# One feature's rows loaded by SyncE for six tiles instead of five, and SyncE's first loads in another order

## The chip, the cores and the metric

The kernel runs on one core of one Trainium2 chip. The metric is the device time of one execution in microseconds, compared as the median of several runs. The engines of the core are TensorE (PE, with PEld for its weight loads), VectorE (DVE), ScalarE (ACT), GpSimd (POOL) and SyncE (SP). SyncE computes nothing; it issues DMAs. GpSimd issues the indirect DMAs that gather table rows.

## The reference

A recommendation model's tower over a batch of 2048. Each of 26 features picks one row of 128 floats from its own table; with the dense input that makes 27 vectors. All pairwise dot products (351) and the dense input go through three dense layers.

```python
e = jnp.stack([tbl_0[ids[:, 0]], ..., tbl_25[ids[:, 25]]], axis=1)      # 2048 x 26 x 128
combined = jnp.concatenate([e, r_dense_x[:, None, :]], axis=1)          # 2048 x 27 x 128
interact = jnp.einsum('bfd,bgd->bfg', combined, combined)
z = interact[:, _TRIU_I, _TRIU_J]                                       # 351 pairs
h = jnp.concatenate([z, r_dense_x], axis=1)
h = jnp.maximum(h @ W_top1 + b_top1, 0.0)                               # 479 -> 512
h = jnp.maximum(h @ W_top2 + b_top2, 0.0)                               # 512 -> 256
y = h @ W_top3                                                          # 256 -> 1
```

Tables have 1000 to 125000 rows.

## The kernel before, in words

The batch is 16 tiles of 128 samples, taken in pairs: 8 blocks ("superblocks") s = 0 to 7 with tiles t = 0 and 1, written (s, t) here. Rows of features come in three ways:

- **Lookup by matmul**, eight features with tables of 1000 rows (`ONEHOT`). The tables lie in SBUF, split in a high and a low part. VectorE builds a one-hot matrix from the ids (`build`, L908), and TensorE multiplies it with the table (`lookup_part`, L453). The ids of block s + 1 must first be spread over the partitions: `spread_ids(u, half)` is a DMA of SyncE from `ids_dram` (L333 as one DMA, L336 as two, by the block). VectorE then shifts them once per half (L900) and builds four features of the half. The lookups of block s + 1 run between the Gram products of block s: half 0 in its tile 0, half 1 in its tile 1.
- **Gather by GpSimd**, the other 18 features: one indirect DMA per feature and tile (L403), in four parts with a semaphore each: groups 0 to 2, group 3, group 4 (features 0, 3, 6, 9), group 5.
- **Row by row by SyncE**, feature 9 (`BY_ROW`) in the tiles of `BY_ROW_TILES`: 128 DMAs of 512 bytes each (L364), whose addresses SyncE first loads into its registers (L359). They are issued in batches of 16 (`load_rows`), so 8 batches make a tile; `BATCHES` says how many batches go into each slot of SyncE's program. GpSimd leaves out feature 9 in these tiles.

TensorE transposes the rows of a group into PSUM (`rows_fill(s, t, g)`, L494) and ScalarE copies them into `features` (the "drain"). Then come the Gram products (`gram`, L523), which VectorE packs into pairs, and for the previous block the three layers (L540 to L564). In the last block the layers are done tile by tile, and the fill of group 4 of tile (7,1) stands between parts of the first layer of tile (7,0).

**SyncE's program** is one queue, carried out in the order in which it is written. First the ids, the eight tables in two DMAs each, and the dense rows of block 0. Then

```python
            sp.wait_ge(ids_ready, 1)
            sp.dma_start(ids_dram, ids_rows[0:SUPER * NT, :]).then_inc(ids_stored, 16)
            sp.wait_ge(ids_stored, 16)
```

(L324 to L326), then the spread of block 1 and the weights, in an order that the change touches, and then a loop over slots (s, t) from (1,0) to (7,1): wait until tile t of the block before is drained, `load_dense` (L311), some batches of `load_rows`, and, except in block 7, `spread_ids(s + 1, t)`. `spread_ids` begins with a wait for the one-hots that still use the ids to be overwritten (`onehot_built`, L330). The first layer's weights for the pairs are loaded with 28 DMAs (`W1Z_RUNS`, L342), and five more DMAs bring the other weights (L344 to L349).

Of the kernel before, what the change touches and what calls it, by code (L numbers as in the profile page):

```python
# [22 lines left out]
def dlrm_tower(nc, dense, ids, tables, w1, b1, w2, b2, w3, out):  # L23
# [5 lines left out]
    P = 128  # L29
    B, D = dense.shape  # L30
# [7 lines left out]
    N1, N2 = w1.shape[1], w2.shape[1]  # L38
    PAIRS = F * (F - 1) // 2
# [15 lines left out]
    SLOTS = GATHERED + [NF]  # L55

    ROW_BATCH, ROW_BYTES = 16, 4 * D
    BY_ROW, BY_ROW_TILES = 9, [(2, 0), (3, 0), (4, 1), (5, 1), (7, 0)]
    BATCHES = [3, 3, 4] * 4 + [0, 0]

    def by_row(s, t, f):
        return f == BY_ROW and (s, t) in BY_ROW_TILES
# [33 lines left out]
    def first_tile(phase):  # L96
        return 0 if slot(phase, 0) < slot(phase, 1) else 1

    W1Z_RUNS = []
    row = 0  # L100
    for i in range(F - 1):
        at, left = ZAT[i // ZB] + i % ZB * ZN[i // ZB], F - 1 - i
        while left:
            n = min(left, ZK - at % ZK)
            W1Z_RUNS.append((at // ZK, at % ZK, row, n))
            at, row, left = at + n, row + n, left - n
# [24 lines left out]
    with ctx:  # L131
        def sb(name, shape, dt):
            return ctx.enter_context(nc.sbuf_tensor(name, shape, dt))
# [4 lines left out]
        def sem(name):  # L138
            return ctx.enter_context(nc.semaphore(name))
# [29 lines left out]
        w1z_raw = [h1[0:ZK, 0:2, :].rearrange("p a b -> p (a b)"), h1[0:ZK, 2:4, :].rearrange("p a b -> p (a b)"),  # L169
                   h2[0:ZK, :, :].rearrange("p a b -> p (a b)")]  # L170
# [14 lines left out]
        w1d = sb("w1d", [P, N1], fp32)  # L185
        w2_sb = sb("w2_sb", [P, N1 // P, N2], fp32)
        w3_rows = sb("w3_rows", [P, N2], fp32)
        b1_sb = sb("b1_sb", [P, N1 // P], fp32)
        b2_rows = sb("b2_rows", [P, N2], fp32)
# [24 lines left out]
        w1z_loaded = sem("w1z_loaded")  # L214
        w1z_zeroed = sem("w1z_zeroed")
        weights_loaded = sem("weights_loaded")
# [57 lines left out]
        def ids_half_of(half):  # L274
            return ids_all[0:RP, half * NL // 2:(half + 1) * NL // 2].rearrange("p g j c -> p (g j) c")
# [18 lines left out]
        def wait_drained(eng, s, name):  # L294
            bank, count = fill_of(s, name)
            eng.wait_ge(bank_drained[bank], count)
# [7 lines left out]
        @block.sync  # L304
        def _(sp):
            ids_v = ids.rearrange("(p t) f -> p t f", t=TILES)

            sp.dma_start(gather_ids[:, :, :], ids_v).then_inc(gather_ids_loaded, 16)

            def load_dense(t, tile):  # L310
                sp.dma_start(rows[:, t, DENSE_SLOT, :], dense_v[:, tile, :]).then_inc(dense_loaded[t], 16)  # L311

            for k, f in enumerate(ONEHOT):
                rows_v = tables[f].rearrange("(p k) d -> p k d", k=CH)
                if k == ROWS_PLACES:
                    sp.wait_ge(pads_zeroed[2], 1)
                elif k == NO - 1:
                    sp.wait_ge(grams_zeroed, 1)
                sp.dma_start(table_raw[k][0:RS], rows_v[0:RS]).then_inc(table_loaded[k], 16)
                sp.dma_start(table_raw[k][RS:RP], rows_v[RS:RP]).then_inc(table_loaded[k], 16)  # L320
                if k < 2:
                    load_dense(k, k)
# [5 lines that stand above are left out]
            def spread_ids(u, half):  # L328

                sp.wait_ge(onehot_built, (u - 1) * NO + (half + 1) * HALF)  # L330
                row = ids_dram[u * NT + half * HALF:u * NT + (half + 1) * HALF, :]
                if first_tile(u % RING) == 0:
                    sp.dma_start(ids_half_of(half), bass.AP(row.tensor, row.offset, [[0, RP], [SB, HALF], [1, SB]])).then_inc(ids_spread[half], 16)  # L333
                else:
                    for t in range(2):
                        sp.dma_start(ids_half_of(half)[:, :, (1 - t) * P:(2 - t) * P],  # L336
                                     bass.AP(row.tensor, row.offset + t * P, [[0, RP], [SB, HALF], [1, P]])).then_inc(ids_spread[half], 16)

            spread_ids(1, 0)
            sp.wait_ge(w1z_zeroed, 2)  # L340
            for c, at, row, n in W1Z_RUNS:
                sp.dma_start(w1z_raw[c][at:at + n, :], w1[row:row + n, :]).then_inc(w1z_loaded, 16)  # L342
            spread_ids(1, 1)
            sp.dma_start(w1d[:, :], w1[PAIRS:PAIRS + D, :]).then_inc(weights_loaded, 16)  # L344
            sp.dma_start(w2_sb[:, :, :], w2.rearrange("(c p) n -> p c n", p=P)).then_inc(weights_loaded, 16)
            sp.dma_start(w3_rows[:, :], bass.AP(w3.tensor, w3.offset, [[0, P], [1, N2]])).then_inc(weights_loaded, 16)
            sp.dma_start(b1_sb[:, :], b1.rearrange("(c p) -> p c", p=P),
                         allow_slow_non_contiguous=True).then_inc(weights_loaded, 16)
            sp.dma_start(b2_rows[:, :], bass.AP(b2.tensor, b2.offset, [[0, P], [1, N2]])).then_inc(weights_loaded, 16)  # L349

            def load_rows(batch):

                n, c = batch // (P // ROW_BATCH), batch % (P // ROW_BATCH) * ROW_BATCH
                s, t = BY_ROW_TILES[n]
                if n >= 2:
                    before, at = BY_ROW_TILES[n - 2]
                    wait_drained(sp, before, ROWT[at][ROW_GROUP])
                k = s * NT + NO
                _, places = nc.values_load_multi_w_load_instructions(  # L359
                    row_ids[k:k + 1, t, c:c + ROW_BATCH], engines=[mybir.EngineType.SP],  # L360
                    min_val=0, max_val=(tables[BY_ROW].shape[0] - 1) * ROW_BYTES,
                    skip_runtime_bounds_check_because="row numbers lie within their table")
                for j, place in enumerate(places):
                    sp.dma_start(rows_by_row[c + j:c + j + 1, n % 2, :].bitcast(u8),  # L364
                                 by_row_bytes[bass.ds(place, ROW_BYTES)].unsqueeze(0)).then_inc(rows_by_row_loaded[n % 2], 16)

            batches = iter(range(len(BY_ROW_TILES) * (P // ROW_BATCH)))
            by_row_bytes = tables[BY_ROW].rearrange("v d -> (v d)").bitcast(u8)
            sp.wait_ge(row_ids_ready, 1)
            for s in range(1, SUPER):  # L370
                for t in range(2):

                    wait_drained(sp, s - 1, ROWT[t][-1])
                    load_dense(t, s * 2 + t)
                    for batch in itertools.islice(batches, BATCHES[2 * (s - 1) + t]):
                        load_rows(batch)
                    if s < SUPER - 1:
                        spread_ids(s + 1, t)
            assert next(batches, None) is None
            sp.wait_ge(y_ready, SUPER + 1)  # L380
            sp.dma_start(out.rearrange("(p t) o -> p (t o)", t=TILES), y[:, :]).then_inc(out_stored, 16)
            sp.wait_ge(out_stored, 16)
# [706 lines left out]
```

## Time and profile before

| what | value |
|---|---|
| median of 3 runs | 391.38 us (389.79 to 392.91) |
| the profiled execution | 390.72 us |
| its span, first to last instruction | 388.6 us |
| mean granted TensorE clock | 0.996 |
| busy: PE, PEld, DVE, ACT, POOL | 364.7, 348.1, 211.0, 241.0, 275.8 us |

The span is that of one execution recorded by the profiler; the 2.12 us between it and the execution's time lie around it. Busy times count instructions of computation and, on POOL, the gathers; DMA issues of SyncE are not in a busy time and are read from its own queue (SPq).

### The profile page before, as it was taken

What the parts mean: (1) busy time and instruction counts of PE and PEld (TensorE: products, weight loads), DVE (VectorE), ACT (ScalarE), POOL (GpSimd) and SP (SyncE); (2) the same over time, 40 slices, a digit from 0 to 9 for tenths busy, and PEclk for the clock granted to TensorE, in tenths of its full rate; (3) what the DMA queues carried; (4) which work ended last, traced back from release to release, by engine and by line L of the source; (5) the groups of instructions that cost most, each with busy time, mean ns of one, the idle gap of its engine ahead of it and who ended that gap; (6) DMA issues with size and microseconds to landing.
All of it is one profiled execution on the core that took longest, in us unless ns stands there. A gap on an engine that the chain in (4) does not pass through costs nothing. (4 is left out here: it accounts for less than half of the span.)

```text
span 388.6 us, 9370 instructions
## 1 busy us (share of the span) xinstructions
PE 364.7 (94%) x2924; PEld 348.1 (90%) x2924; DVE 211.0 (54%) x792; ACT 241.0 (62%) x713; POOL 275.8 (71%) x290
## 2 busy tenths in 40 slices
PE   3988989799999999999998999989999998999987
PEld 1978979699899999999897999979999997999885
DVE  7897566614756456453666346463564543840344
ACT  5546678545766676665765566656667666567562
POOL 5777777777777777777777777777777777777400
PEclk9999999989999999999999999999999999999999
DMA  8954612222131322213213132122314214111100
GB/s 228 264 147 110 179 55 84 57 74 71 51 89 52 89 57 63 76 51 67 79 51 91 55 83 58 57 84 55 86 55 89 57 51 94 56 48 57 41 2 1
DMA packets 23434, 30.24 MB, mean 78 GB/s; under 512 B 12722, under 2 KB 16378, under 8 KB 23385
## 3 DMA queue, kind: packets, MB, share of 16 engines
q0 software_dynamic: 9056, 18.56, 18.6%
q1 hardware_dynamic: 14329, 11.09, 10.3%
q8 instruction: 23, 0.38, 0.4%
q14 instruction: 26, 0.21, 0.2%
HBM read 29.59 MB, written 0.05 MB: 76 GB/s over the span
## 5 line engine op out<-in xcount | busy, mean ns | idle before, releaser
L403 POOL DMA_INDIRECT rows<-in_tbl,gather_ids x283 | 275.0, 972 | 88.6 <-issue 86.0
L731 ACT ACTIVATE gram_sb<-gramp 27x104 f32<-27x104 f32 x488 | 121.6, 249 | 72.5 <-PE gramp L523 67.3
L908 DVE TENSOR_SCALAR onehot<-ids_all 125x256 fp32r<-125x256 f16 x512 | 130.2, 315 | 62.9 <-PE lookp L453 58.4
L523 PE MATMUL gramp<-features 128*123 128x104 f32 x992 | 122.7, 269 | 3.3 <-ACT features L731 1.8
L523 PEld LDWEIGHTS gramp<-features 128*123 128x123 f32 x992 | 116.3, 187 | 5.4 <-issue 5.1
L453 PE MATMUL lookp<-onehot,table_hi 125*128 125x256 f32 x512 | 78.9, 295 | 2.7 <-DVE onehot L908 2.7
L453 PE MATMUL lookp<-onehot,table_lo 125*128 125x256 f32 x512 | 75.6, 291 | 0.0
L453 PEld LDWEIGHTS lookp<-onehot,table_hi 125*128 125x128 f32 x512 | 66.9, 193 | 5.8 <-DVE onehot L908 5.1
L453 PEld LDWEIGHTS lookp<-onehot,table_lo 125*128 125x128 f32 x512 | 66.0, 192 | 0.0
L919 DVE STREAM_TRANSPOSE gram_sb<-gram_sb 128x832 f32<-128x832 f32 (+2 forms) x18 | 17.1, 948 | 61.7 <-issue 44.0
L731 ACT ACTIVATE features<-fillp 128x512 f32<-128x512 f32 (+1 forms) x64 | 34.7, 547 | 8.7 <-PE fillp L494 8.2
L731 ACT ACTIVATE features<-gramp 128x512 f32<-128x512 f32 (+2 forms) x36 | 30.6, 851 | 14.7 <-PE gramp L494 10.6
L731 ACT ACTIVATE features<-lookp 128x512 f32<-128x512 f32 x32 | 26.1, 861 | 16.9 <-PE lookp L453 16.6
L494 PE MATMUL fillp<-ident,rows 128*128 128x128 f32 x176 | 30.1, 275 | 1.6 <-DMA rows<-in_tbl,gather_ids 1.2
L557 PE MATMUL mlpp<-w_sb,h 128*128 128x256 f32 x112 | 28.9, 380 | 0.0
L494 PEld LDWEIGHTS fillp<-ident,rows 128*128 128x128 f32 x176 | 21.6, 141 | 5.0 <-ACT features L731 1.5
L797 ACT ACTIVATE h<-mlpp,b_sb 128x256 f32<-128x256 f32 x28 | 11.8, 471 | 22.5 <-PE mlpp L546 22.5
L546 PE MATMUL mlpp<-zT_hi,w1z_hi 126*128 126x256 f32 x84 | 25.0, 298 | 0.0
L546 PE MATMUL mlpp<-zT_lo,w1z_hi 126*128 126x256 f32 x84 | 23.8, 283 | 0.0
L546 PE MATMUL mlpp<-zT_hi,w1z_lo 126*128 126x256 f32 x84 | 23.7, 282 | 0.0
L494 PE MATMUL gramp<-ident,rows 128*128 128x128 f32 x123 | 18.8, 274 | 5.1 <-DMA rows<-in_tbl,gather_ids 4.9
L557 PEld LDWEIGHTS mlpp<-w_sb,h 128*128 128x128 f32 x112 | 19.1, 191 | 1.4
(86 smaller groups left out, 247.8 us busy)
## 6 DMA issues: line engine op xcount, KB each, us to landing
rows_by_row<-in_tbl SPq DMA_DIRECT2D x640, 0.5 KB
rows<-in_tbl,gather_ids POOLq DMA_INDIRECT x283, 2.5
ids_all<-ids_dram SPq DMA_DIRECT2D x8, 250.0 KB
features<-in_tbl SPq DMA_DIRECT2D x4, 448.0 KB
ids_all<-ids_dram SPq DMA_DIRECT2D x12, 125.0 KB
rows<-in_r_dense_x SPq DMA_DIRECT2D x16, 64.0 KB, 4.2
rows<-in_tbl SPq DMA_DIRECT2D x2, 448.0 KB
w_sb<-in_W_top SPq DMA_DIRECT2D x1, 512.0 KB, 5.0
```

Of the source, the lines that this page charges most:

```text
L403: pool.indirect_dma_start(rows[:, t, SLOTS.index(f), :], None, tables[f], bass.IndirectOffsetOnAxis(ap=gather_ids[:, s * 2 + t, f:f + 1], ...
L453: last = pe.matmul(lookp[g % 2][:, j * SB:(j + 1) * SB], table[:, k, c, :], onehot[:, k % HOTS, c, :], start=(half == 0 and c == 0), stop= ...
L494: last = pe.transpose(fillp[bank][:, j * D:(j + 1) * D], src, ident[:, :])
L523: last = pe.matmul(bank[0:GW, q * 4 * GC:(q + 1) * 4 * GC], quad.rearrange("d j f -> d (j f)")[:, 0:GW], quad[:, :, 0:GC], start=True, sto ...
L546: last = pe.matmul(units(n), w[:, c, n * P:(n + 1) * P], zT[:, c, :], start=False, stop=(c == ZC - 1 and w is w1z_lo), skip_group_check=True)
L557: last = pe.matmul(mlpp[:, 0, t * N2:(t + 1) * N2], h1[:, c, t * P:(t + 1) * P], w2_sb[:, c, :], start=(c == 0), stop=(c == N1 // P - 1))
L731: return act.activation(o, i, ACT.Copy)
L797: last = act.activation(h1[:, n, :], mlpp[:, half, n % 2 * SB:(n % 2 + 1) * SB], ACT.Relu, bias=b1_sb[:, n:n + 1])
L908: last = dve.tensor_scalar(onehot[:, k % HOTS, c, :], ids_all[0:RP, g, j, :], float(c), None, ALU.is_equal)
L919: return dve.transpose(gramsT[:, :, :].rearrange("p g f -> p (g f)")[:, flat], grams[:, :, :].rearrange("p g q -> p (g q)")[:, flat])
```

## The change

Feature 9 is loaded row by row for six tiles, (1,1), (3,0), (4,0), (5,1), (6,1), (7,1), and no longer for (2,0), (3,0), (4,1), (5,1), (7,0). That is 48 batches in place of 40. In SyncE's program the 28 loads of the pairs' weights now come ahead of `spread_ids(1, 0)`, two batches of rows come between `spread_ids(1, 0)` and `spread_ids(1, 1)`, and the other 46 are spread over all 14 slots. `load_rows` itself is the same and only stands elsewhere.

```diff
-    BY_ROW, BY_ROW_TILES = 9, [(2, 0), (3, 0), (4, 1), (5, 1), (7, 0)]
-    BATCHES = [3, 3, 4] * 4 + [0, 0]
+    BY_ROW, BY_ROW_TILES = 9, [(1, 1), (3, 0), (4, 0), (5, 1), (6, 1), (7, 1)]
+    FIRST_BATCHES, BATCHES = 2, [3, 2, 4, 3, 3, 4, 3, 3, 4, 3, 3, 4, 3, 4]
...
-            spread_ids(1, 0)
-            sp.wait_ge(w1z_zeroed, 2)
-            for c, at, row, n in W1Z_RUNS:
-                sp.dma_start(w1z_raw[c][at:at + n, :], w1[row:row + n, :]).then_inc(w1z_loaded, 16)
-            spread_ids(1, 1)
-            sp.dma_start(w1d[:, :], w1[PAIRS:PAIRS + D, :]).then_inc(weights_loaded, 16)
...
+            sp.wait_ge(w1z_zeroed, 2)
+            for c, at, row, n in W1Z_RUNS:
+                sp.dma_start(w1z_raw[c][at:at + n, :], w1[row:row + n, :]).then_inc(w1z_loaded, 16)
+            spread_ids(1, 0)
             batches = iter(range(len(BY_ROW_TILES) * (P // ROW_BATCH)))
             by_row_bytes = tables[BY_ROW].rearrange("v d -> (v d)").bitcast(u8)
             sp.wait_ge(row_ids_ready, 1)
+            for batch in itertools.islice(batches, FIRST_BATCHES):
+                load_rows(batch)
+            spread_ids(1, 1)
+            sp.dma_start(w1d[:, :], w1[PAIRS:PAIRS + D, :]).then_inc(weights_loaded, 16)
...
```

How it stands in the built program, on SyncE's queue. The first place is its start, behind the last table load. `ids_dram` is the copy of the ids in HBM, `ids_all` their spread form, and `h` the buffer into which the pairs' weights are loaded. Before:

```order
L320 DMA gram_sb<-in_tbl 13x1024
L325 DMA ids_dram<-ids_rows 72x256 [waits ids_ready]
L336 DMA ids_all<-ids_dram 125x4x128 [waits onehot_built,ids_stored]
L336 DMA ids_all<-ids_dram 125x4x128
L342 DMA h<-in_W_top 26x512 [waits w1z_zeroed]
L342 DMA h<-in_W_top 25x512
```

And in the changed kernel:

```order
L320 DMA gram_sb<-in_tbl 13x1024
L325 DMA ids_dram<-ids_rows 72x256 [waits ids_ready]
L357 DMA h<-in_W_top 26x512 [waits w1z_zeroed,ids_stored]
L357 DMA h<-in_W_top 25x512
L357 DMA h<-in_W_top 24x512
```

The weight loads have moved ahead of the spread, and the wait for `ids_stored` now stands before the first of them.

The second place is the end of the weight loads, up to the first slot. Before:

```order
L342 DMA h<-in_W_top 1x512
L336 DMA ids_all<-ids_dram 125x4x128 [waits onehot_built]
L336 DMA ids_all<-ids_dram 125x4x128
L344 DMA w1d<-in_W_top 128x512
L345 DMA w_sb<-in_W_top 128x4x256
L346 DMA w_rows<-in_W_top 128x256
L347 DMA b_sb<-in_b_top 128x4x1
L349 DMA b_rows<-in_b_top 128x256
L311 DMA rows<-in_r_dense_x 128x128 [waits bank_drained0,row_ids_ready]
```

And in the changed kernel:

```order
L357 DMA h<-in_W_top 1x512
L336 DMA ids_all<-ids_dram 125x4x128 [waits onehot_built]
L336 DMA ids_all<-ids_dram 125x4x128
L347 TENSOR_LOAD row_ids [waits row_ids_ready]
L352 DMA rows_by_row<-in_tbl 1x512 x16
L347 TENSOR_LOAD row_ids
L352 DMA rows_by_row<-in_tbl 1x512 x16
L336 DMA ids_all<-ids_dram 125x4x128 [waits onehot_built]
L336 DMA ids_all<-ids_dram 125x4x128
L365 DMA w1d<-in_W_top 128x512
L366 DMA w_sb<-in_W_top 128x4x256
```

Two batches of rows and both halves of the first spread now stand between the pairs' weights and the other weights.

The third place is the end of the queue, from the last spread on. Before:

```order
L364 DMA rows_by_row<-in_tbl 1x512 x16
L336 DMA ids_all<-ids_dram 125x4x128 [waits onehot_built]
L336 DMA ids_all<-ids_dram 125x4x128
L311 DMA rows<-in_r_dense_x 128x128 [waits bank_drained0] x2
L381 DMA out_y<-y 128x16 [waits y_ready]
```

And in the changed kernel, from the dense load of slot (7,1) on:

```order
L311 DMA rows<-in_r_dense_x 128x128 [waits bank_drained0]
L347 TENSOR_LOAD row_ids [waits bank_drained2]
L352 DMA rows_by_row<-in_tbl 1x512 x16
L347 TENSOR_LOAD row_ids [waits bank_drained2]
L352 DMA rows_by_row<-in_tbl 1x512 x16
L347 TENSOR_LOAD row_ids [waits bank_drained2]
L352 DMA rows_by_row<-in_tbl 1x512 x16
L347 TENSOR_LOAD row_ids [waits bank_drained2]
L352 DMA rows_by_row<-in_tbl 1x512 x16
L383 DMA out_y<-y 128x16 [waits y_ready]
```

Three batches in slot (7,0) and these four in slot (7,1) now stand behind the last spread, where none stood.

## Rows read from the trace of the kernel before

**Rows 1.** The page's group: line, engine, count; busy, mean ns; idle before, releaser.

```profile
L403 POOL DMA_INDIRECT rows<-in_tbl,gather_ids x283 | 275.0, 972 | 88.6 <-issue 86.0
```

**Rows 2.** PE's timeline: start us, us, work, count, [idle before, releaser].

```profile
75.14 0.63 PE L494 MATMUL gramp<-ident,rows 128*128 128x128 f32 x4 [2.08 <-DMA rows<-in_tbl,gather_ids]
76.43 0.30 PE L494 MATMUL fillp<-ident,rows 128*128 128x128 f32 x1 [0.66 <-DMA rows<-in_tbl,gather_ids]
...
256.53 0.63 PE L494 MATMUL gramp<-ident,rows 128*128 128x128 f32 x4 [1.62 <-DMA rows<-in_tbl,gather_ids]
...
329.40 0.74 PE L453 MATMUL lookp<-onehot,table_hi 125*128 125x256 f32 x4 [0.98 <-DVE onehot L908]
...
368.25 0.60 PE L494 MATMUL gramp<-ident,rows 128*128 128x128 f32 x4
```

**Rows 3.** VectorE's timeline, the shift of the ids.

```profile
34.13 0.49 DVE L900 TENSOR_SCALAR ids_all<-ids_all,minus_row 125x1024 f16<-125x1024 f16 x1
...
327.79 0.49 DVE L900 TENSOR_SCALAR ids_all<-ids_all,minus_row 125x1024 f16<-125x1024 f16 x1 [6.06 <-DMA ids_all<-ids_dram]
```

**Rows 4.** SyncE's queue, slots (2,0), (6,1) and the end.

```profile
84.68 0.37 SPq L311 DMA_DIRECT2D rows<-in_r_dense_x  x1
86.39 24.95 SPq L364 DMA_DIRECT2D rows_by_row<-in_tbl  x64
...
294.05 1.88 SPq L311 DMA_DIRECT2D rows<-in_r_dense_x  x1
297.23 24.95 SPq L364 DMA_DIRECT2D rows_by_row<-in_tbl  x64
322.23 0.95 SPq L336 DMA_DIRECT2D ids_all<-ids_dram  x2
323.22 2.37 SPq L311 DMA_DIRECT2D rows<-in_r_dense_x  x1
```

**Rows 5.** SyncE's queue, 9 to 51 us; rows x1 and x16 from narrower windows.

```profile
9.21 0.37 SPq L325 DMA_DIRECT2D ids_dram<-ids_rows  x1
22.12 1.05 SPq L336 DMA_DIRECT2D ids_all<-ids_dram  x2
23.22 2.06 SPq L342 DMA_DIRECT2D h<-in_W_top  x1
23.22 11.19 SPq L342 DMA_DIRECT2D h<-in_W_top  x28
34.45 2.28 SPq L336 DMA_DIRECT2D ids_all<-ids_dram  x2
36.78 3.53 SPq L344 DMA_DIRECT2D w1d<-in_W_top  x1
...
43.17 0.38 SPq L311 DMA_DIRECT2D rows<-in_r_dense_x  x1
44.94 5.73 SPq L364 DMA_DIRECT2D rows_by_row<-in_tbl  x16
```

**Rows 6.** Waits of SyncE's queue, 0 to 24 us: total, times, longest.

```profile
SPq L330 <- DVE onehot L908: 11.2, 1, 11.2
SPq L336 <- DMA ids_dram<-ids_rows: 1.3, 1, 1.3
```

**Rows 7.** DMA engines' busy tenths, 16 to 24 us in 40 slices of 0.2.

```profile
DMA  9999999979998999994979984686300009202339
```

**Rows 8.** DMA issues: count, KB each, median us to landing.

```profile
rows<-in_r_dense_x SPq DMA_DIRECT2D x16, 64.0 KB, 4.2
...
out_y<-y SPq DMA_DIRECT2D x1, 8.0 KB, 1.4
```

**Rows 9.** PE by windows: us, busy (x), granted clock, DMA share, GB/s.

```profile
76.00:78.00 2.00, 1.57 (x6) 0.65 0.13 34
78.00:80.00 2.00, 2.00 (x11) 0.50 0.22 66
80.00:82.00 2.00, 2.00 (x19) 1.00 0.20 57
```

More of the change, by code:

```diff
@@ L337, in spread_ids @@
                                      bass.AP(row.tensor, row.offset + t * P, [[0, RP], [SB, HALF], [1, P]])).then_inc(ids_spread[half], 16)
-            spread_ids(1, 0)
-            sp.wait_ge(w1z_zeroed, 2)
-            for c, at, row, n in W1Z_RUNS:
-                sp.dma_start(w1z_raw[c][at:at + n, :], w1[row:row + n, :]).then_inc(w1z_loaded, 16)
-            spread_ids(1, 1)
-            sp.dma_start(w1d[:, :], w1[PAIRS:PAIRS + D, :]).then_inc(weights_loaded, 16)
[L345 to L349, printed above, removed]
             def load_rows(batch):
@@ L369, in _ @@
             sp.wait_ge(row_ids_ready, 1)
+            for batch in itertools.islice(batches, FIRST_BATCHES):
+                load_rows(batch)
+            spread_ids(1, 1)
+            sp.dma_start(w1d[:, :], w1[PAIRS:PAIRS + D, :]).then_inc(weights_loaded, 16)
+            sp.dma_start(w2_sb[:, :, :], w2.rearrange("(c p) n -> p c n", p=P)).then_inc(weights_loaded, 16)
+            sp.dma_start(w3_rows[:, :], bass.AP(w3.tensor, w3.offset, [[0, P], [1, N2]])).then_inc(weights_loaded, 16)
+            sp.dma_start(b1_sb[:, :], b1.rearrange("(c p) -> p c", p=P),
+                         allow_slow_non_contiguous=True).then_inc(weights_loaded, 16)
+            sp.dma_start(b2_rows[:, :], bass.AP(b2.tensor, b2.offset, [[0, P], [1, N2]])).then_inc(weights_loaded, 16)
             for s in range(1, SUPER):
```

## The prediction

> **What bounds the kernel now.** I read the page's groups first, then the places where PE stopped, then what those waited for, and from there SyncE's own queue in order of time.
>
> GpSimd's gathers come without a pause: 283 of them, 972 ns each, and between them only 86.0 us of "issue" [rows 1]. TensorE (PE) stops for gathered rows in three even tiles, at the fill of group 4: (1,0), (4,0) and (5,0). The first stop is 2.08 us and 0.66 more for group 5, the last 1.62 [rows 2]. So from (1,0) to (5,0) GpSimd sets PE's pace, and after that PE runs by itself, with one stop more: at 329.40 it waits 0.98 us for one-hot rows [rows 2]. The cause is in VectorE's row at 327.79, which waited 6.06 us for the DMA of the ids [rows 3]. SyncE (SP) issues these ids at 322.23, straight after its last batch of rows [rows 4]. A third resource is thus full: **SyncE**. From 22.12 on its rows follow each other with gaps that register loads fill [rows 4, 5]. Its idle time before the end is the stretch from 9.58 to 22.12.
>
> **What ends that idle stretch** decides this case. The view of waits puts 11.2 us of it to the one-hot and the last 1.3 us to the DMA ids_dram<-ids_rows [rows 6]. In the code the wait for `ids_stored` (L326) stands ahead of the wait for the one-hot (L330). A queue meets its waits in that order, so what held SP until 22.12 was the store of the ids; the 11.2 us are a label. The store was issued at 9.21, behind 16 table loads on the same queue; the DMA engines are nine tenths busy until 20.8, and idle only from 21.8 [rows 7]. **The change leaves L326 where it is and puts the W1 loads behind it**: in the order of the changed kernel their first row waits for `ids_stored`. So they start at 22.12, not at 9.6, and nothing of the idle stretch is filled.
>
> **SyncE's queue, step by step.** Up to `load_dense` of slot (1,0), which starts at 43.17 before [rows 5]:
> - 28 W1 loads. Before 11.19 us, 2.06 of it the first one's, behind the spread; the other 27 take 0.34 each [rows 5]. Now first in line: 28 x 0.34 = 9.5, from 22.12 to 31.6.
> - spread_ids(1, 0): 1.05 at 22.12, but 2.28 for the other half behind the 28 W1 loads at 34.45 [rows 5]. This half now stands behind them: 2.3 (1.05 is the low end), to 33.9.
> - Two batches. One is 5.73 for 16 rows [rows 5]; four are 24.95 [rows 4], so 0.68 lies between two; from `load_dense` (43.17 + 0.37) to the first row at 44.94 pass 1.4. 1.4 + 2 x 5.73 + 0.68 = 13.5, to 47.4.
> - spread_ids(1, 1) and the five weights: 34.45 to 43.17 before, 8.7 us. In this 2.28 + 3.53 is backlog of the two DMAs [rows 5], where a spread behind plain rows and the load after it take 0.95 + 2.37 [rows 4]; so 6.2 is the low end. I take 7.5: `load_dense` (1,0) starts at 54.9, 11.7 later than before (9.2 to 12.9 by the ends).
>
> From (1,0) to the start of (7,0) before has 40 batches, after 39 (48, less 2 ahead and 7 behind). One less gives back 5.73 + 0.68 = 6.4. So every slot from (2,0) on begins 11.7 - 6.4 = **5.3 us later**, and `load_dense` (7,0) moves from 323.22 [rows 4] to 328.5. Slot (7,0): four batches after such a spread took 294.05 to 322.18, 28.1 us [rows 4]; three are 21.7, to 350.2. Slot (7,1): four after a single-DMA spread took 84.68 to 111.34, 26.7 us [rows 4], so the last row is issued at 376.9. No view shows when one row lands. The nearest are the 8 KB store of y with 1.4 us and the 64 KB dense tile with 4.2 us [rows 8]; half a KB is nearer to the first: **378.3** (377 to 381.1).
>
> By the Trainium skill, "DMA: Bandwidth & Descriptors", section "Issuing engines are not separate DMA queues", starting DMAs on another engine saves only sequencer time, usually small beside the transfer. By that rule the eight added batches would cost next to nothing; here a row of 512 bytes holds SP for 0.36 us [rows 5], and the trace decides against it.
>
> **What it costs the others.** The early lateness is covered. VectorE takes the first spread's ids at 34.13 [rows 3]; they would land some 5.6 us after 31.6 (as 322.23 to 327.79 [rows 3, 4]), or up to 2 later, so PE is late by 0 to 3.5 us. The 2.74 us that PE waits at (1,0) [rows 2] take most of that, the later stops the rest. The weights are first used after (1,0)'s fills begin, at 70, and are issued by 55. GpSimd issues one gather less, 1.25 us. But at (5,0), the last tile where PE waits for it, the tiles by row so far are three before and three after: that floor stays. At the last fill of group 4 (368.25) PE has no wait for a gather [rows 2], so the earlier end of the gathers is worth 0. If the stop of 1.62 at (5,0) went too, PE would only come earlier to what follows.
>
> Two places late in the run are not covered.
> - The ids for (7,1) land 5.3 later, and PE was already waiting for them: its lookup at 329.40 becomes 334.7.
> - The fill of group 4 of (7,1) is now by row. PE was there at 368.25 [rows 2], would be there at 373.6 (375 with the clock, below), and waits for SP's last row until 378.3. That is **10.05 us later than before**, and contains the 5.3.
>
> Behind it stands the tail, 368.25 to 388.6. The stop also costs clock: after the 2.74 us at (1,0), TensorE was granted 0.65 in 76 to 78 and 0.50 in 78 to 80, the level of 1.2 GHz, and 1.00 in 80 to 82 [rows 9]: 2 x 0.35 + 2 x 0.5 = 1.7 us of work lost. The new stop, 3 to 5 us, is longer than that one: I add 1.7 (0 is the other end). The same at 335 is covered by the later stop.
>
> **Sum.** Span 388.6 + 10.05 + 1.7 = 400.35. The profiled execution is 390.72, 2.12 more than its span, so 402.5. The median of the three runs is 391.38, 0.7 above the profiled one; I leave that in the range.
>
> **Rivals.**
> - *It does what it says* (not slower). If L326 was passed early and the one-hot alone held SP, the W1 loads fill 9.6 to 20.8, slot (1,0) begins at 22.12 + 1.05 + 13.5 + 8.7 = 45.4, and the slots from (2,0) on 2.2 - 6.4 = 4.2 us before their old time. The stop at 329 goes, but the last row lands at 378.3 - 9.5 = 368.8, 0.55 after PE wanted it: 391.3, and 389.0 if it lands sooner and the stop's time is kept. It decides at the start of the first W1 load, 10 or 22. For it speaks the label of 11.2 us; against it the order in the code and the 1.3 us that ended the wait. Chance 0.05.
>  By the Trainium skill, "DMA: Bandwidth & Descriptors", section "Anatomy of one DMA" (a fit for DMAs that GpSimd issues), 36 KB take 2.0 us and a little: by that the store would be over at 11.3, and this rival would hold.
> - *Only the ids are late.* If SP's last two slots take over 3 us less than their rows before, its rows are there before PE, and only the 5.3 stays: 396.0, with the clock 397.7. Against it: the pitch of the batches hardly varied. 0.07.
> - *More than that.* Row loads stall behind the spread, the slots slip further, or the half clock lasts longer: 407 to 410. 0.06.
> - The forecast: 0.82.
>
> **How the numbers follow.** 9.2 in place of 11.7 and no loss of clock give 398.3; 12.9 and a landing of 4.2 us give 406.5. That all fall to one side is unlikely: 398 to 406 holds about 8 in 10. A measurement here can tell about 1%, 3.9 us, from no change; all but the first rival lie beyond it.
>
> **What would show it.** After: the first W1 load at 22.1; `load_dense` (1,0) at 53 to 56; SP's last row at about 377; VectorE waiting some 11 us for ids until 333; PE waiting for rows_by_row at its last group 4 until about 378, and half clock behind it. If the W1 loads begin near 10, the whole sum is wrong. If PE's last fill of group 4 starts near 374 with no wait, the batches were cheaper than I say.

## The result and the profile after

The changed kernel takes 400.82 us (median of 5 runs, 398.66 to 403.06), the kernel before 392.2 (389.79 to 394.88). The ratio is 1.0234 with a 95% interval of 1.0187 to 1.0282: slower, by 8.6 us of the medians; the lower end of the interval stands just under 2%. The forecast was 402.5, within 398 to 406; its own ratio, 402.5 / 390.72 = 1.030, lies above the interval. The profiled execution is the fastest of the five, 398.66 us with a span of 396.8, 8.2 more than the 388.6 before. The forecast of 402.5 was summed from a profiled execution, and is 3.8 too high against this one.

SyncE's queue, start us and us of issue. These rows answer to [rows 5]:

```profile
9.05 0.36 SPq L325 DMA_DIRECT2D ids_dram<-ids_rows  x1
22.28 10.52 SPq L357 DMA_DIRECT2D h<-in_W_top  x28
32.85 1.20 SPq L336 DMA_DIRECT2D ids_all<-ids_dram  x2
35.46 14.21 SPq L352 DMA_DIRECT2D rows_by_row<-in_tbl  x32
49.72 0.91 SPq L336 DMA_DIRECT2D ids_all<-ids_dram  x2
50.67 1.90 SPq L365 DMA_DIRECT2D w1d<-in_W_top  x1
...
54.91 0.43 SPq L311 DMA_DIRECT2D rows<-in_r_dense_x  x1
```

The idle stretch is still there, 9.4 to 22.3. The weight loads begin when the store of the ids is over, and the view of SyncE's waits now puts the whole stretch to it:

```profile
SPq L357 <- DMA ids_dram<-ids_rows: 12.8, 1, 12.8
```

So the 11.2 us under the one-hot's name in [rows 6] were the same wait. `load_dense` of slot (1,0) starts at 54.91, 11.7 later than before.

The end of the same queue, to hold against [rows 4]:

```profile
301.60 25.06 SPq L352 DMA_DIRECT2D rows_by_row<-in_tbl  x64
326.71 0.99 SPq L336 DMA_DIRECT2D ids_all<-ids_dram  x2
327.74 1.63 SPq L311 DMA_DIRECT2D rows<-in_r_dense_x  x1
330.66 18.49 SPq L352 DMA_DIRECT2D rows_by_row<-in_tbl  x48
349.20 0.37 SPq L311 DMA_DIRECT2D rows<-in_r_dense_x  x1
350.87 24.87 SPq L352 DMA_DIRECT2D rows_by_row<-in_tbl  x64
```

The last spread is issued at 326.71 in place of 322.23, 4.5 later, and the seven batches behind it end at 375.74. What follows is in the timelines of VectorE and PE, against [rows 3] and [rows 2]:

```profile
331.80 0.55 DVE L902 TENSOR_SCALAR ids_all<-ids_all,minus_row 125x1024 f16<-125x1024 f16 x1 [7.78 <-DMA ids_all<-ids_dram]
```

```profile
41.45 2.15 PE L455 MATMUL lookp<-onehot,table_hi 125*128 125x256 f32 x8 [2.77 <-DVE onehot L910]
...
302.77 0.30 PE L496 MATMUL fillp<-ident,rows 128*128 128x128 f32 x1 [1.99 <-DMA rows<-in_tbl,gather_ids]
...
333.39 0.73 PE L455 MATMUL lookp<-onehot,table_hi 125*128 125x256 f32 x4 [2.69 <-DVE onehot L910]
...
373.96 0.49 PE L496 MATMUL gramp<-ident,rows 128*128 128x128 f32 x3
376.74 0.33 PE L496 MATMUL gramp<-ident,rows_by_row 128*128 128x128 f32 x1 [2.29 <-DMA rows_by_row<-in_tbl]
```

PE makes three long stops for SyncE: 2.77 us for the first ids, 2.69 for the last ids, 2.29 for the last row. The first stop is covered: at (1,0) PE has no wait for gathers any more. The last one sets the end. The three gathered features of the group go ahead at 373.96; the fourth, by row, starts at 376.74 where it would have started at 368.57 before (368.25 and three of 0.11). That is 8.2 us, the whole difference of the spans. PE itself comes to this group 5.7 us later than before (373.96 against 368.25): 4.0 at the lookup behind the late ids (333.39 against 329.40) and 1.7 by the half clock that follows. TensorE's clock, by windows as in [rows 9], around the second and the third stop:

```profile
334.00:336.00 2.00, 1.60 (x11) 0.77 0.11 34
336.00:338.00 2.00, 2.00 (x11) 0.50 0.23 66
338.00:340.00 2.00, 2.00 (x18) 0.88 0.14 38
374.00:376.00 2.00, 0.45 (x5) 1.00 0.01 2
376.00:378.00 2.00, 1.26 (x11) 1.00 0.00 1
378.00:380.00 2.00, 1.88 (x18) 1.00 0.03 8
```

Half clock comes behind the second stop (2 x (0.23 + 0.50 + 0.12) = 1.7 us of work), where the third one covers it, and not behind the third.

### The profile page after: what moved, and what is told of

Its sections match the earlier page's. It is cut to its first block and busy times, and to the rows that moved or that the text cites. A ratio compares the mean times of both kernels' runs of the same rounds, so it can differ in the third digit from the quotient of the medians.

```text
span 396.8 us, 9632 instructions
## 1 busy us (share of the span) xinstructions
PE 367.2 (93%) x2924; PEld 349.9 (88%) x2924; DVE 211.2 (53%) x792; ACT 240.7 (61%) x713; POOL 275.2 (69%) x289
## 5 line engine op out<-in xcount | busy, mean ns | idle before, releaser
L525 PE MATMUL gramp<-features 128*123 128x104 f32 x992 | 124.3, 271 | 3.3 <-ACT features L733 1.8
L525 PEld LDWEIGHTS gramp<-features 128*123 128x123 f32 x992 | 118.0, 190 | 5.3 <-issue 5.1
L455 PE MATMUL lookp<-onehot,table_hi 125*128 125x256 f32 x512 | 79.7, 297 | 7.6 <-DVE onehot L910 7.5
L455 PEld LDWEIGHTS lookp<-onehot,table_hi 125*128 125x128 f32 x512 | 67.3, 193 | 11.2 <-DVE onehot L910 10.6
L455 PE MATMUL lookp<-onehot,table_lo 125*128 125x256 f32 x512 | 76.4, 293 | 0.0
L455 PEld LDWEIGHTS lookp<-onehot,table_lo 125*128 125x128 f32 x512 | 66.9, 194 | 0.0
L733 ACT ACTIVATE features<-gramp 128x512 f32<-128x512 f32 (+2 forms) x36 | 30.5, 848 | 13.9 <-PE gramp L496 9.6
L799 ACT ACTIVATE h<-mlpp,b_sb 128x256 f32<-128x256 f32 x28 | 11.8, 471 | 22.4 <-PE mlpp L548 22.4
L902 DVE TENSOR_SCALAR ids_all<-ids_all,minus_row 125x1024 f16<-125x1024 f16 x14 | 7.1, 504 | 31.8 <-DMA ids_all<-ids_dram 31.8
```

Source lines behind the costliest of these rows:

```text
L455: last = pe.matmul(lookp[g % 2][:, j * SB:(j + 1) * SB], table[:, k, c, :], onehot[:, k % HOTS, c, :], start=(half == 0 and c == 0), stop= ...
L525: last = pe.matmul(bank[0:GW, q * 4 * GC:(q + 1) * 4 * GC], quad.rearrange("d j f -> d (j f)")[:, 0:GW], quad[:, :, 0:GC], start=True, sto ...
L733: return act.activation(o, i, ACT.Copy)
L799: last = act.activation(h1[:, n, :], mlpp[:, half, n % 2 * SB:(n % 2 + 1) * SB], ACT.Relu, bias=b1_sb[:, n:n + 1])
L902: dve.tensor_scalar(numbers, numbers, minus_row[0:RP, :], None, ALU.add).then_inc(ids_shifted, 1)
```

## The experiments

All ratios are to the kernel before on the same chip, with 95% intervals. The medians before were 392.20 us beside the change, 392.55 beside the order alone, the tiles alone, the moved wait and the last tile gathered, 391.61 beside the last two of the table and 392.75 beside the others. Spans and waits are of one profiled execution each, and these differ among themselves: where the wait for `ids_stored` stands at its old place, SyncE comes out of it at 22.1 to 25.4 us. Without a note, only SyncE's program or the tables of tiles and batches are edited, and line numbers of the kernels differ by up to three.

| kernel | median us | ratio | interval |
|---|---|---|---|
| the change | 400.82 | 1.0234 | 1.0187 to 1.0282 |
| wait moved behind the weight loads | 399.65 | 1.0117 | 1.0051 to 1.0184 |
| last tile gathered | 390.99 | 0.9953 | 0.9914 to 0.9991 |
| order alone | 393.34 | 0.9998 | 0.9951 to 1.0045 |
| tiles alone | 403.04 | 1.0213 | 1.0148 to 1.0277 |
| last rows loaded, not used | 398.35 | 1.0143 | 1.0081 to 1.0205 |
| every spread ahead of its rows | 404.73 | 1.0313 | 1.0248 to 1.0379 |
| store of the ids by ScalarE | 399.44 | one run, no ratio | |
| the old start, five tiles, every spread ahead | 404.14 | 1.0292 | 1.0233 to 1.0350 |
| before, only the last spread ahead | 389.92 | 0.9936 | 0.9906 to 0.9966 |
| the same with five other tiles | 391.93 | 1.0002 | 0.9976 to 1.0029 |

**1. Which half of the change costs: the order or the tiles?** The order alone: tiles and batches of before, the weight loads ahead of the first spread.

```diff
-    BY_ROW, BY_ROW_TILES = 9, [(1, 1), (3, 0), (4, 0), (5, 1), (6, 1), (7, 1)]
-    FIRST_BATCHES, BATCHES = 2, [3, 2, 4, 3, 3, 4, 3, 3, 4, 3, 3, 4, 3, 4]
+    BY_ROW, BY_ROW_TILES = 9, [(2, 0), (3, 0), (4, 1), (5, 1), (7, 0)]
+    FIRST_BATCHES, BATCHES = 0, [3, 3, 4] * 4 + [0, 0]
```

> The order alone: weight loads ahead of spread_ids(1, 0), but tiles and batches of the kernel before, none ahead. My theory: the weight loads start at 22.3 as there, only the first spread is late by 10 us; PE waits 2.8 us for it near 41 and has it back at (1,0), load_dense (1,0) near 43, ratio 0.997 to 1.003. Rival (the order itself costs, through the late first ids): ratio 1.005 to 1.01.

Ratio 0.9998. PE waits 4.10 us for the late first ids, more than I expected, and has them back at (1,0), where its wait for gathers is gone; `load_dense` (1,0) is at 44.5. Within its interval of half a per cent the order neither gains nor costs.

The tiles alone, with SyncE's old order:

```diff
-    BY_ROW, BY_ROW_TILES = 9, [(2, 0), (3, 0), (4, 1), (5, 1), (7, 0)]
-    BATCHES = [3, 3, 4] * 4 + [0, 0]
+    BY_ROW, BY_ROW_TILES = 9, [(1, 1), (3, 0), (4, 0), (5, 1), (6, 1), (7, 1)]
+    BATCHES = [3, 4, 4, 3, 3, 4, 3, 3, 4, 3, 3, 4, 3, 4]
```

> The tiles alone: SyncE's order of before, six tiles by row, 48 batches over the slots (3, 4, 4, 3, 3, 4, 3, 3, 4, 3, 3, 4, 3, 4). My theory: from slot (2,0) on SyncE is some 1.7 us later than in the changed kernel, last row issued near 377.5, ratio to before 1.022 to 1.030. Rival (it is the new order that made the changed kernel slow): ratio near 1.00.

Ratio 1.0213, where 1.022 to 1.030 was expected: the tiles are the whole loss. The last row is issued by 380.0, and PE waits for the last ids and the last row, 5.78 and 2.23 us. The last row is 4.3 later than in the changed kernel, not 1.7; 2.0 of the 2.6 between them are a later start of SyncE in this execution (slot (1,0) at 45.1, not 43.17).

**2. Is it the wait for `ids_stored` that keeps the idle stretch idle?** One line moved:

```diff
             sp.dma_start(ids_dram, ids_rows[0:SUPER * NT, :]).then_inc(ids_stored, 16)
-            sp.wait_ge(ids_stored, 16)
...
+            sp.wait_ge(ids_stored, 16)
             spread_ids(1, 0)
```

> The changed kernel with one line moved: the wait for ids_stored stands behind the 28 weight loads, directly ahead of spread_ids(1, 0). My theory (the stored ids hold SyncE until 22.3, and everything later is SyncE's lateness): the weight loads are issued from 9.4 to about 20, load_dense (1,0) starts near 45 instead of 54.9, the last row is issued near 367 instead of 375.7, PE's waits of 2.7 and 2.3 us at the end go, time 389 to 392, ratio to before 0.995 to 1.003. Rival (the batches in the last two slots cost by themselves, by standing behind the last spread): little changes, ratio 1.02. Rival (weight loads ahead of the store's end collide with table loads or gathers): first lookups late, ratio between 1.005 and 1.02 with a wait of PE before 40 us.

```profile
9.29 0.36 SPq L325 DMA_DIRECT2D ids_dram<-ids_rows  x1
9.70 20.50 SPq L356 DMA_DIRECT2D h<-in_W_top  x28
30.31 4.17 SPq L335 DMA_DIRECT2D ids_all<-ids_dram  x2
35.89 14.12 SPq L351 DMA_DIRECT2D rows_by_row<-in_tbl  x32
```

**My expectation fell.** The loads begin at 9.7, as they should, but issuing them takes 20.5 us instead of 10.5, and the rows start at 35.89, 0.4 later than the 35.46 of the changed kernel. SyncE waits for no semaphore in this stretch; it is held in the issues. They stand behind the table loads, and in this trace the DMA engines are full until 22 us and 0.88 busy from 22 to 24. The first twelve loads take 13.9 us, to 23.6, one of them alone 4.1; the other sixteen take 6.6. The slow issues thus coincide with the full engines; whether the depth of SyncE's own queue or the load of the engines holds them is not separated. What the earlier start won, these issues and the spread behind them (4.17 us, not 1.20) took back.

The last row is issued at 376.3, PE waits 1.26 and 4.16 us for ids and row, and the span is 398.7. Behind the stop of 4.16 us half clock does come in the tail (PE's row, then windows as in [rows 9]):

```profile
377.33 0.33 PE L496 MATMUL gramp<-ident,rows_by_row 128*128 128x128 f32 x1 [4.16 <-DMA rows_by_row<-in_tbl]
...
376.00:378.00 2.00, 0.67 (x6) 1.00 0.00 1
378.00:380.00 2.00, 2.00 (x13) 0.60 0.00 0
380.00:382.00 2.00, 2.00 (x13) 0.55 0.04 8
```

That is 2 x (0.40 + 0.45) = 1.7 us of work. The ratio, 1.0117, is lower than that of the change, but the intervals nearly touch, the trace shows nothing gained, and the median of its four runs, 399.65, is 1.018 of the 392.55 before: I don't read a gain in it.

The store itself on another queue, in a single run: ScalarE issues it.

```diff
+            act.wait_ge(ids_ready, 1)
+            act.dma_start(ids_dram, ids_rows[0:SUPER * NT, :]).then_inc(ids_stored, 16)
```

(the two lines of SyncE's program go)

> The changed kernel with the store of the ids issued by ScalarE, on its own queue, instead of by SyncE behind the table loads. My theory (the store waits in its queue behind the tables, not for its own transfer): ids_stored is reached by 12 and the first weight load is issued near 12 instead of 22.3. These loads then stand behind the tables themselves and take some 18 us to issue, as with the wait moved, so load_dense (1,0) is still at 53 to 56 and the time is 397 to 402. Rival (the store is slow because the DMA engines are full, whichever queue): first weight load at 20 or later.

The first line is the store on ScalarE's queue: ns of its issue (least, median, most), then the us at which it starts.

```profile
L862 ACTq DMA_DIRECT2D ids_dram<-ids_rows x1: 596/596/596, 5.6 to 5.6; - x1
...
14.30 13.42 SPq L355 DMA_DIRECT2D h<-in_W_top  x28
27.76 5.27 SPq L334 DMA_DIRECT2D ids_all<-ids_dram  x2
34.44 14.29 SPq L350 DMA_DIRECT2D rows_by_row<-in_tbl  x32
```

SyncE is free at 14.3, not 22.3, and not at 12 as I expected. Of the 8.0 us, 3.5 come from an earlier issue: ScalarE issues the store at 5.6, where SyncE was still busy with its table loads and came to it at 9.05. The other 4.5 are a shorter flight, 8.7 us in place of 13.2. So the store's time depended on where it was issued, which speaks against "slow on whichever queue"; but 8.7 us for 36 KB on a queue of its own is still long, and only eight of the sixteen table loads were issued before it, so what of the flight is the queue and what the load of the engines stays open. And again the loads and the spread take what was won, 18.7 us (the loads alone 13.4, where I expected some 18) against 11.8 in the changed kernel: the first row is 1.0 us earlier, `load_dense` (1,0) is at 54.06, the time 399.44.

**3. Ids or rows?** All 48 batches stay, but the rows of (7,1) are gathered by GpSimd as well and those are used:

```diff
-        return f == BY_ROW and (s, t) in BY_ROW_TILES
+        return f == BY_ROW and (s, t) in BY_ROW_TILES[:-1]
```

(and SyncE waits for its last rows before the end of the program, ahead of the store of y)

> The changed kernel with all its 48 batches in place, but nobody waits for the last tile's rows: GpSimd gathers feature 9 of (7,1) too, and PE reads that. SyncE's queue, and with it the late ids, stay as in the changed kernel. My theory (two late arrivals, the ids worth 5.3 and the last rows, which contain them and add the rest): only the wait for rows_by_row goes, 2.3 us, so ratio to before 1.012 to 1.018 and a profiled span near 394.5. Rival (the last rows alone set the end, the ids are covered): ratio 1.00. Rival (contention by the added row loads): ratio stays at 1.02.

Ratio 1.0143, as expected: taken at their middles, the rows as such are worth about 0.9% of the 2.3%, and the rest stays with nobody waiting for them. The two intervals overlap, so the 0.9% is uncertain; that a loss remains is not. In the late part of the trace PE has one long stop left, for the one-hot behind the late ids:

```profile
335.34 2.35 PE L456 MATMUL lookp<-onehot,table_hi 125*128 125x256 f32 x8 [5.53 <-DVE onehot L911]
```

That the span is 397.0 and not 394.5 has its cause there. SyncE was 1.8 us later than in the changed kernel's trace (last spread at 328.52), and the half clock behind this longer stop lasts longer, with no later wait to cover it:

```profile
334.00:336.00 2.00, 0.66 (x3) 0.71 0.25 67
336.00:338.00 2.00, 2.00 (x10) 0.50 0.13 34
338.00:340.00 2.00, 2.00 (x11) 0.50 0.26 66
340.00:342.00 2.00, 2.00 (x13) 0.58 0.14 38
```

That is 2 x (0.29 + 0.50 + 0.50 + 0.42) = 3.4 us; about 0.2 of it falls before 335.34, while PE still stands, so some 3.2 us of work are lost.

The last tile taken back altogether, 40 batches:

```diff
-    BY_ROW, BY_ROW_TILES = 9, [(1, 1), (3, 0), (4, 0), (5, 1), (6, 1), (7, 1)]
-    FIRST_BATCHES, BATCHES = 2, [3, 2, 4, 3, 3, 4, 3, 3, 4, 3, 3, 4, 3, 4]
+    BY_ROW, BY_ROW_TILES = 9, [(1, 1), (3, 0), (4, 0), (5, 1), (6, 1)]
+    FIRST_BATCHES, BATCHES = 2, [3, 2, 4, 3, 3, 4, 3, 3, 4, 3, 3, 3, 0, 0]
```

> The changed kernel with tile (7,1) gathered by GpSimd again (40 batches, the last eight left out). My theory: the wait of 2.29 us for rows_by_row at the last group 4 goes, the wait of 2.69 for the one-hot of (7,1) stays: 2.3 us less than the changed kernel, profiled span 394.5, ratio to before 1.010 to 1.017. Rival (only the last row sets the end): ratio 1.00. Rival (contention of the row loads all over the run): ratio stays at 1.02.

Ratio 0.9953, better than before, where I expected 1.010 to 1.017. I had not seen what my own table does: 40 batches leave three, not four, in slot (6,1). One batch less stands before the last spread, which is issued at 323.14 although slot (1,0) began at 57.1; VectorE waits 2.86 us for it, and PE not at all:

```profile
328.20 0.53 DVE L902 TENSOR_SCALAR ids_all<-ids_all,minus_row 125x1024 f16<-125x1024 f16 x1 [2.86 <-DMA ids_all<-ids_dram]
```

So 6.4 us of SyncE's work ahead of the last spread and the seven batches behind it make the step from 0.995 to 1.023.

**4. Take away the late ids and keep the late rows.** In the changed kernel every spread goes ahead of its slot's batches:

```diff
                     load_dense(t, s * 2 + t)
+                    if s < SUPER - 1:
+                        spread_ids(s + 1, t)
                     for batch in itertools.islice(batches, BATCHES[2 * (s - 1) + t]):
                         load_rows(batch)
-                    if s < SUPER - 1:
-                        spread_ids(s + 1, t)
```

> The changed kernel with spread_ids ahead of the batches in each slot, instead of behind them; six tiles stay. VectorE's waits for ids (31.8 us in the changed kernel) go but for the first, PE's 2.69 at (7,1) too. My theory: the time stays within 2 us of the changed kernel, ratio 1.015 to 1.023, because PE only comes earlier to the last fill of group 4 and waits there about 5 us for a row that is still issued near 375.7. Rival (the late ids are what costs, the last row follows from them): ratio 1.00 to 1.01.

Ratio 1.0313, where 1.015 to 1.023 was expected.

```profile
371.48 0.49 PE L496 MATMUL gramp<-ident,rows 128*128 128x128 f32 x3
380.86 0.47 PE L496 MATMUL gramp<-ident,rows_by_row 128*128 128x128 f32 x1 [8.88 <-DMA rows_by_row<-in_tbl]
```

VectorE waits for no ids after the first half, PE is at the last group 2.5 us earlier than in the changed kernel, and the end is 6.6 later: the last row decides, as the first theory says. Of the 6.6 us, 4.1 are the row's (380.86 against 376.74). The other 2.5 lie in the tail, where the granted clock was 0.50 from 378 to 386 us and 0.78 from 386 to 388, some 3.0 us of work from 380.86 on. The last slices of the page's clock show it too:

```profile
PEclk9999699999999999999998999999999999999689
```

That the row is later than expected (issued by 379.85) has two causes: SyncE's slot (1,0) began 3.5 us later than in the changed kernel, and there is a new wait: a spread ahead of the rows meets one-hots that are not yet built, SyncE stops for them (4.5 us, at (2,0)), and the batches wait behind. The two make 8.0; some 4 us come back, as the dense loads no longer stand behind a spread. PE also waits 2.90 us for a row at 216.23. The same in the old start with five tiles:

> The kernel before with spread_ids ahead of the batches in each slot, and five tiles by row: (1,1), (3,0), (4,0), (5,1), (6,1). The old start, so SyncE has all its lead. My theory: VectorE's wait of 6.1 for the ids of (7,1) and PE's 1.4 behind it go; the gather of (4,0) ends 1.25 earlier, and what PE gets back is held by the gathers of (5,0), (6,0) and (7,0) to some 1.7 us: ratio to before 0.993 to 0.998, span near 387. Rival (the gathers' floors take all of it): 1.00.

```profile
SPq L333 <- DVE onehot L908: 13.0, 4, 4.9
```

SyncE loses 15 us in such waits (13.0 and 2.2), and PE waits for rows in three tiles:

```profile
106.55 0.48 PE L494 MATMUL gramp<-ident,rows_by_row 128*128 128x128 f32 x1 [5.87 <-DMA rows_by_row<-in_tbl]
...
222.00 0.47 PE L494 MATMUL gramp<-ident,rows_by_row 128*128 128x128 f32 x1 [5.89 <-DMA rows_by_row<-in_tbl]
...
337.69 0.41 PE L494 MATMUL gramp<-ident,rows_by_row 128*128 128x128 f32 x1 [2.20 <-DMA rows_by_row<-in_tbl]
```

Ratio 1.0292 where 0.993 to 0.998 was expected. The edit put a wait ahead of a queue that had no slack. Not all of the loss is the edit's: the second of these stops, at (4,0), has a cause of its own, which experiment 5 shows at 3.81 us.

**5. One spread alone.** The kernel before, with spread_ids(7, 1) ahead of the four batches of slot (6,1), where its one-hots are built:

```diff
                     load_dense(t, s * 2 + t)
+                    if (s, t) == (SUPER - 2, 1):
+                        spread_ids(s + 1, t)
...
-                    if s < SUPER - 1:
+                    if s < SUPER - 1 and (s, t) != (SUPER - 2, 1):
                         spread_ids(s + 1, t)
```

> The kernel before with one spread moved: spread_ids(7, 1) stands ahead of the four batches of slot (6,1), all others stay behind theirs. The one-hots that it waits for are built by then, so SyncE should not stop for it. My theory: VectorE's wait of 6.1 us and PE's 1.4 us behind it go, nothing else moves, ratio to before 0.995 to 0.999. Rival (the spread's traffic then meets the gathers of (6,0), on which PE has 0.4 us to spare): ratio 1.00 or a little above.

Ratio 0.9936, 0.9906 to 0.9966, 389.92 us: **faster than both kernels**, if only by 0.6% against the one before, and a little more than the 0.1 to 0.5% expected. The spread is issued without a wait for one-hots, and VectorE takes the ids at 323.12 without a wait; PE has no stop at the lookup behind it:

```profile
298.11 1.82 SPq L336 DMA_DIRECT2D ids_all<-ids_dram  x2
...
323.12 0.47 DVE L902 TENSOR_SCALAR ids_all<-ids_all,minus_row 125x1024 f16<-125x1024 f16 x1
```

The same with the tiles (1,1), (3,0), (4,0), (5,1), (6,1):

> The same with five tiles by row at (1,1), (3,0), (4,0), (5,1), (6,1), SyncE's start as before. My theory: PE's stop at (4,0) shrinks too, ratio 0.993 to 0.998, no wait for rows_by_row anywhere. Rival (a gain in mid-run is all taken by the later gathers): as the run with only the spread moved.

```profile
213.93 0.47 PE L496 MATMUL gramp<-ident,rows_by_row 128*128 128x128 f32 x1 [3.81 <-DMA rows_by_row<-in_tbl]
```

Ratio 1.0002, neither the 0.993 to 0.998 of my theory nor the 0.994 of the rival: there is a wait for rows_by_row after all. A tile by row at (4,0) instead of (4,1) needs the 24th batch, and by the old table that stands in slot (4,1), behind the spread and the dense load; PE waits 3.81 us for it. What spares GpSimd a gather comes at SyncE's price.

## Why the prediction was right, and where not

- **The bound.** That SyncE's queue is full and sets the end, right: the last spread issued 4.5 late (5.3 forecast), last row issued by 375.74 (376.9). VectorE waited 7.78 us for the ids until 331.80, not some 11 until 333, as it was itself 2.3 later in asking for them. Experiments 3 and 4 show both arrivals one by one.
- **The start of the weight loads at 22.1**, right: 22.28. That the one-hot's 11.2 us were the store's is shown by the wait of 12.8, by the loads that begin at 9.7 with the wait moved, and by the store on another queue.
- **Why the stretch isn't filled**, half right. The wait is the first hindrance; with it gone the issues themselves stall while the tables are loaded. The rival "it does what it says" took the loads at full speed, 11.2 us, from 9.6 on; they take 20.5. Its 391.3 us could not come about by that edit.
- **The sum up to slot (1,0)**: 54.9 forecast, 54.91 measured, by errors that cancel. Weight loads 10.5, not 9.5; first spread 1.2, not 2.3; the two batches 14.2, not 12.1, since the spread's backlog fell on them; second spread and weights 5.2, not 7.5, below my low end of 6.2.
- **The way to (7,0)**: 327.74, not 328.5. The slots (1,0) and (1,1) took 34.4 us for five batches, against 41.5 for six, so one batch gave back 7.1, not 6.4.
- **The landing**: the last issue ends at 375.74, PE starts at 376.74; 1.0, not 1.4.
- **The fill of group 4**: 10.05 forecast, 8.2 measured. Beside the above, I let the whole group wait; the three gathered features went ahead, 0.3 us.
- **The clock in the tail**: 1.7 forecast, 0 in the profiled execution. The prediction took a stop of 3 to 5 us; it was 2.29, and no half clock followed. Behind the 4.16 us of the kernel with the wait moved it did follow, and cost 1.7. In the changed kernel it came behind the stop at 333, covered. The four other executions had a mean clock of 0.979 to 0.983, against 0.991 in the profiled one, and were 1.6 to 4.4 us longer; whether they lost it in the tail no trace shows.
- **The number**: span 396.8, not 400.35. Of the 3.6, 1.9 are in the last row and the group and 1.7 in the clock. That the median of 400.82 comes nearer to 402.5 is luck in part: the forecast was made for the profiled execution, and the others of the changed kernel were slower than it.
- **The early lateness is covered**, right: PE waits 2.77 us at 41 and none for gathers at (1,0). **The gathers give nothing at the end**, right; not foreseen was the stop of 0.77 and 1.99 us at (6,0), for gathers issued while the spread of 297.41 was in flight. That the spread slowed them was not tested, and the later stops cover it.

## What to carry to other kernels

Before filling an engine's idle stretch, look at what else stands in the queue that the new work goes to: here a stretch in which the queue's earlier DMAs were still being moved was hardly free, with or without a semaphore. A wait for several semaphores must be read in the order of the code. And where an engine issues DMAs almost without a gap for 300 us, each one added shifts everything behind it; here the gain lay in the order (one spread ahead of four batches gave 0.6%), and only where the moved DMA's own wait was already met.

## What the runs showed of the hardware that was not expected

SyncE can be held by DMA issues alone: 28 loads behind 4 MB of table loads took 20.5 us from 9.7 on and 13.4 from 14.3 on, against 10.5 from 22.3 on, with no semaphore wait in the first case. The store of 36 KB was in flight for 13.2 us on SyncE's queue and for 8.7 on ScalarE's, issued 3.5 earlier.

A stop of PE of 2.29 us brought no half clock, one of 2.69 and 0.40 did, and so did 2.08 and 0.66 before [rows 2, 9]. The 0.77 and 1.99 us at (6,0) brought none (granted clock 1.00 from 300 to 306), though they come to 2.76 in all and the pair before to 2.74, so the sum of the stops alone does not tell. The half clock lasted 3 to 4 us in the two places where it came, and over 6 behind the stop of 5.53 in experiment 3.
